# Another merge order for two token halves and a background weight chain in a four-block kernel

## The edit

The string is replaced by another with the same number of each character. The order within each of the three streams is untouched.

```diff
-MERGE = ("0101b01b00101b00bbbb1000bbb11000b1bb00b1010bbb1101b00111100b01b100b11b1b1bb011b0010bb11000b0010b1110"
-         "00b011b0b10b101101b10b01bb01b0b1b0110b11bb00b1010011101b0bb01b010bb10110b010b10b10b10001b10011110b00"
-         "10b10011b000101000101110101100101100101011001001001010111011111011101")
+MERGE = ("010b10b10011b0b100b11bb0001bbb1000bbbb100110101b01b001010b01b1b01b00b011b1b01bb0bbb010bb1bb010010000"
+         "1bb1110110111110b1b0b1b10100110b0b1b1bbb0b0110011101b0bb00110011b0101010bb1b0b101000b1bb00b001110100"
+         "b1011b001000011000101110101100110101001011001000100100101111111111101")
```

## The program it belongs to

```python
x = L0(x, cond)   # adaLN, causal attention (16 heads of 8), MLP with exact GELU
x = L1(x, cond)   # linear attention: softmax(q) @ (softmax_over_tokens(k)^T v), norm, SiLU, projection
x = L2(x, cond)   # adaLN, full attention, MLP with tanh GELU
x = L3(x, cond)   # ternary weights, 8-bit activations:

wq = clip(round(w / mean|w|), -1, 1) * mean|w|               # eleven weights, 4.7 MB in all
y  = quant8(rmsnorm(x)) @ wq.T                               # "bitlinear"
params = bitlinear chain of five on silu(cond)               # wa0, wa1, wa2, wa3, wa4
mx = layernorm(x) * (1 + scale) + shift                      # from params
i, f, g = bitlinear(mx, wi), sigmoid(bitlinear(mx, wf)), bitlinear(mx, wg)
h  = scan(f * h + silu(i) * (1 - f))
x += gate * bitlinear(rmsnorm(h) * silu(g), wo)
x += gate * bitlinear(silu(gate_half) * up_half, wm2)        # of bitlinear(mx2, wm1)
```

## Where the time went without the edit

| | before |
|---|---|
| median of three runs | 350.29 us (349.54 to 352.67) |
| span of the profiled execution | 347.1 us (no other time of this execution is on record) |
| TensorE matmul busy | 214.5 us (62%) |
| VectorE busy | 238.2 us (69%) |
| ScalarE busy | 145.8 us (42%) |
| GpSimd busy | 87.3 us (25%) |

### One profiled run, no edit

One profiled execution on the slowest core, in us unless ns is written; L12 is line 12 of the kernel. 1 busy time (PEld: TensorE's weight loads), 2 busy tenths in 40 slices (PEclk: granted clock), 3 DMA queues, 4 the chain that ended last, 5 costly groups with the idle time before them and its releaser, 6 DMA issues.

```text
span 347.1 us, 5938 instructions
## 1 busy us (share of the span) xinstructions
PE 214.5 (62%) x2241; PEld 129.5 (37%) x2243; DVE 238.2 (69%) x654; ACT 145.8 (42%) x331; POOL 87.3 (25%) x124
## 2 busy tenths in 40 slices
PE   2786976859874886637758857996642341224442
PEld 2644654444333665323445634442321220111221
DVE  5573348897659598696895955446679495785675
ACT  2064891133641221003043334477577554556652
POOL 8320009332211002152320001214052134052330
PEclk9995555555999576567685855597655555555555
DMA  8992000000000000000000000000000000000001
GB/s 268 462 318 76 2 1 2 2 3 0 1 0 0 2 0 0 3 0 2 2 2 2 5 0 2 1 0 0 0 0 1 2 0 1 0 1 0 0 0 60
DMA packets 3515, 10.58 MB, mean 30 GB/s; under 512 B 496, under 2 KB 2560, under 8 KB 3200
## 3 DMA queue, kind: packets, MB, share of 16 engines
q1 hardware_dynamic: 3168, 9.90, 7.9%
q10 hardware_dynamic: 288, 0.30, 0.3%
q0 software_dynamic: 32, 0.02, 0.0%
HBM read 9.69 MB, written 0.52 MB: 29 GB/s over the span
## 4 chain that ended last, share of the span: by engine, by line
DVE 18%; PE 14%; ACT 11%; issue 5%; POOL 3%; DVEq 0%; ACTq 0%
ACT w L618 3%; PE psA L1389 3%; ACT w3c L606 2%; PE psA L1245 2%; PE psD L1245 2%; PE psF L1296 2%; ACT pT L726 1%; DVE xn L1006 1%; DVE vbd L1202 1%; DVE mx L1145 1%; ACT w L601 1%; DVE smax L1052 1%; PE psA L1384 1%; ACT kbd L689 1%; POOL rms L497 1%
## 5 line engine op out<-in xcount | busy, mean ns | idle before, releaser
L495 POOL TENSOR_SCALAR veps<-mv 128x4 f32<-128x4 f32 x16 | 3.8, 235 | 129.3 <-DVE mv L770 129.3
L641 ACT ACTIVATE pr<-sub 128x512 f32<-128x512 f32 x16 | 9.9, 626 | 42.3 <-DVE sub L1056 42.3
L618 ACT ACTIVATE w<-vbd,const,afac 128x128 f32<-128x128 f32 x40 | 16.4, 483 | 9.8 <-DVE afac L1000 9.8
L518 POOL TENSOR_SCALAR w<-w,winv 128x768 f32<-128x768 f32 (+5 forms) x17 | 13.3, 800 | 27.2 <-DVE winv L941 27.2
L1389 PE MATMUL psA<-kbd,w 128*128 128x512 f32 x32 | 17.3, 693 | 0.0
L1482 PE MATMUL psD<-identb,kbd 128*128 128x128 bf16 x32 | 4.9, 308 | 19.6 <-DVE kbd L1227 19.6
L497 POOL TENSOR_TENSOR rstd<-veps,const 128x4 f32<-128x4 f32 x16 | 16.3, 1020 | 1.3
L505 POOL TENSOR_TENSOR xm<-xs,modB 128x512 f32<-128x512 f32 x10 | 10.9, 1094 | 21.4 <-DVE xs L1035 21.4
L1245 PE MATMUL psA<-const,xn 128*128 128x128 f32 x40 | 9.7, 388 | 10.2 <-DVE xn L779 10.2
L1085 DVE SCALAR_TENSOR_TENSOR qT<-psA,cols,raw 128x512 f32<-128x512 f32 x8 | 6.0, 750 | 14.5 <-PE psA L1389 7.8
L1245 PE MATMUL psA<-const,pr 128*128 128x128 f32 x48 | 11.8, 394 | 5.4 <-DVE pr L1181 3.9
(11 more groups left out here) (271 smaller groups left out, 650.2 us busy)
## 6 DMA issues: line engine op xcount, KB each, us to landing
w<-w_in SPq DMA_DIRECT2D x1, 4672.0 KB, 21.8
w<-w_in SPq DMA_DIRECT2D x1, 1152.0 KB, 9.7
w<-w_in SPq DMA_DIRECT2D x2, 384.0 KB, 6.0
w<-w_in SPq DMA_DIRECT2D x1, 768.0 KB, 6.9
rows<-rows_in SPq DMA_DIRECT2D x1, 768.0 KB, 24.7
X<-x_in SPq DMA_DIRECT2D x2, 256.0 KB, 4.4
out<-X SPq DMA_DIRECT2D x2, 256.0 KB, 2.3
arows<-arows_in SPq DMA_DIRECT2D x1, 504.0 KB, 23.6
```

Of the source, the lines that this page charges most:

```text
L518: nc.gpsimd.tensor_scalar(w3[:, at:at + n], w3[:, at:at + n], winv[:, w:w + 1], ROUND, ALU.mult, ALU.add)\
L618: last = nc.scalar.activation(zr3[3 * c + slot][:, t * P:(t + 1) * P], z3[3 * c + slot][:, t * P:(t + 1) * P], ACT.Identity, bias=C("round ...
```

## A guess before measuring

Only waits could move the time, with the opening bound by ScalarE's weight sums. The terms -4 - 1.4 + 2 + 0.4 = -3.0 us gave about 347; the stated prediction was 346.7 us, range 338 to 356.

## Timing with the edit

The edit cost 1.9% of the run time.

The kernel became slower: 356.45 us in the median of four runs (355.59 to 359.11) against 349.92 us before, a ratio of 1.0186 with a 95% interval of [1.0142, 1.0230], that is 6.5 us. The profiled execution's span is 354.1 us against 347.1. Medians here take in all runs, while ratios leave out those that took over 1.5% longer than the fastest of the same kernel.

A forecast was written before the change was run, and what follows sets the result against it.

The forecast's parts named there:

- Four microseconds back at the opening: Opening, ScalarE's weight sums: first sum ahead of half 0's scores, next four spread; 4 us back of about 5.2 idle.
- 1.4 us less: Middle: half 1's context steps between half 0's norm and apply hide GpSimd's 0.36 and 1.03 us; 1.4 us less.
- 2 us for five products of the weight chain: Weight chain: five products followed at once by their take, where two were; one took 1.90 us; 2 us more charged.
- 0.4 us at the end: End: half 0's last quantising step ahead of half 1's first up step; up to 2.3 us more, 0.4 charged.
- The strongest rival: Whole kernel: sums bring nothing, three exposed products cost 5.7 us, tail 2.3, less 1.4; about 357 us; no own chance.

## Review

### Why the prediction was wrong

The prediction was 346.7 us with a range of 338 to 356, faster more likely than slower (its own sum, 350.3 - 3.0, gives 347.3); 356.45 us were measured, 1.0186 of before. It took waits away at the opening and in the middle that the new order did not take away, and it put the wait that the order makes at the end at 0.4 us.

**The main cause.** Nearly no work was added, but the new order makes the two halves wait for one another more on engines that keep to their program. In the profile 7.1 us are lost: 4.1 are there when the fourth block starts its first products, since half 0 comes 5.7 us late out of the block before, and 3.0 come in behind them, nearly all just ahead of half 1's first up step (up0, the first product of the last MLP with its SiLU). Three places make these waits:

- In the first MLP, within the first 96 of the 269 steps, half 1's scaling, shift and first product (hid) now stand behind half 0's second product and add. TensorE is busy for 1.19 us of the 4 from 92 us on and begins half 1's hid at 1.2 GHz, and half 1 is 12.8 us late at its next norm. With the first 96 steps alone changed and the old order behind them the kernel was slower by 1.23% [0.69, 1.77], 4.3 us.
- In the linear attention, by step 130, half 0's apply stands behind half 1's context products, 4.3 us behind its norm, and half 0 ends it 13.3 us late. With the order changed from step 94 to step 200 alone the kernel was slower by 0.61% [0.20, 1.03], 2.1 us.
- In the last steps half 1's up0 stands behind two steps of half 0, the quantising and down product of its third tile (uq2) and the scaling of its fourth (um3). Between the two halves' SiLUs lie 5.75 us instead of 2.22, and some 2.8 us are lost. With the last 17 steps put back that distance was 3.91 us and half 1 gained 1.8 us in the trace; the times' intervals were too wide to show it.

The Trainium skill, "PSUM — Partial Sum Buffer", section "Engine vs sequencer instructions", says that the queues of ScalarE, VectorE and GpSimd are strictly first in, first out. The trace agrees: half 1's SiLU at 326.87 us follows half 0's um3 at 325.87.

**What is not settled** is how the 4.1 us divide among the first two places, and which exchange within the first 96 steps costs the time. With only the stretch from step 94 to 200 changed, the halves were 10.6 us late and 2.4 early at the end of the linear attention, against 13.3 and 0.2 late with the whole change; so with the first 96 steps changed too the halves are 2.7 and 2.6 us later there, less than the 4.3 that these steps cost alone. That suggests that part of the 4.3 is made at the joint, where the new order meets the old one; it is not shown, as the clock alone put two other traces 3.1 us apart. With the first 200 steps changed together the ratio was 0.9972 [0.9898, 1.0047], from three of ten runs, while the median of all ten was 351.95 us against 348.5: anything from nothing to 3.5 us. Within the first 96, the first attention alone cost 0.86% [0.36, 1.36] and the first MLP alone 0.89% [0.44, 1.35], 3 us each, and part of each is made at the joint too. Putting half 1's scaling and hid forward inside the new order did not bring the time back, it took 365.1 us. So the gap at 92 us is a wait that the trace shows, but it is not shown that this gap alone has a price.

Step by step:

1. *Four microseconds back at the opening, since the first weight sum stands earlier on ScalarE.* Wrong: none came back. The first sum started at 31.9 us in both traces: in both orders it stands behind the v step of half 1, whose copies started on ScalarE at 30.7 and 30.6 us, after it had idled for them for 3.09 us before and 6.27 after. The prediction looked at scores of half 0, which changed places with the sum, and not at what stood ahead of both. The last sum started 2.8 us later, as more scores stood between the sums; at half 0's first add this was gone (0.5 us early).
2. *1.4 us less, since half 1's ctx steps (the context products) fill the wait in half 0's norm.* The sign was wrong. The two GpSimd instructions it priced this by, at 234.95 and 235.39 us, belong to the norm at the entry to the fourth block; in the wait in question VectorE idled for 0.80 us only, as one of half 1's ctx steps filled the rest before the change too. Filling it with four products and four evictions put apply3 4.3 us behind the norm. At the end of the linear attention half 0 was 13.3 us late and half 1 only 0.2. Over half of half 0's delay was made up, as both halves ran in step afterwards: the order changed from step 94 to step 200 alone cost 0.61% [0.20, 1.03], 2.1 us.
3. *2 us for five products of the weight chain followed at once by the step that takes them out of PSUM.* Not what mattered, and priced by the wrong row: the product of 1.90 us is six matmul instructions on wa4 and was followed at once by its take before the change as well. The three newly exposed products are one instruction each, of 0.34 to 0.50 us. Two of those takes, slots 27 and 29, came 9.0 and 17.6 us earlier than before. The chain's last step was 8.8 us late in the end, for another reason: the last product and its take were placed behind the last scores of both halves.
4. *0.4 us at the end, as half 0's last quantising step moves ahead of half 1's first up step.* The mechanism was right, and its size wrong: some 2.8 us. The prediction had priced a full step at up to 2.3 us and credited nearly all of it back to half 0, whose last step is not on the path; and it did not count that uq2 moved ahead of up0 as well, and that half 1's lin4, which up0 needs, moved behind half 0's up3 (0.9 us or so of the 2.8).
5. *Not looked at:* the first MLP, where half 1 fell 12.8 us behind, and the entry to the fourth block. There half 0's weigh0 now waits for half 1's second MLP product, 2.4 us, and some 4 us of slack, in which half 0 used to wait for the spread parameters, absorbed part of 5.7 + 2.4.

The strongest rival was put at 357 us, close to what was measured, but that is luck for the greater part: it rests on 5.7 us for three exposed products that took 0.34 to 0.50 us each. Its other terms, no gain at the opening and 2.3 us more at the end, held.

### What to carry to other kernels

When several streams share in-order engines, judge a new merge order by the lag of each stream at its stage ends, and look first at what stands directly ahead of a moved step, on every engine that runs it. A wait is filled at no cost only by work that is shorter than the wait; a longer filler delays the stream it was meant to help. Such an order is worth what it is as a whole: the halves' new order with the background's old places took 388.9 us where both halves and background in their old places took some 350, and closing one gap inside the new order took 365.1 us where it had taken 356.5.

### What the runs showed of the hardware

TensorE's clock alone moves the time of such a kernel by half as much as the change did. Two kernels have the same first 200 steps; in their profiles the mean granted clock was 0.685 and 0.659, and TensorE was busy for 207.2 and 214.5 us. At half 1's first add (84.5 us) they stand within 0.1 us of one another. But from 80 to 84 us, with the same instructions in the same order, one was granted 0.93 and the other 0.50 (stretch, length; busy us and instructions of PE, weight loads, VectorE, ScalarE, GpSimd; granted clock, DMA share, GB/s):

```profile
80.00:84.00 4.00, 3.29 (x11) 1.50 (x12) 3.83 (x6) 1.37 (x2) 3.05 (x4) 0.93 0.00 2
```

```profile
80.00:84.00 4.00, 3.39 (x7) 1.92 (x8) 3.83 (x6) 0.53 (x1) 2.95 (x3) 0.50 0.01 2
```

Half 0's second product of the first MLP ended 1.55 us earlier in the first, and half 0 left the second MLP 3.1 us earlier. In the whole change the clock fell to 0.50 from 96 us on after TensorE had been busy for 1.19 of the 4 us before, and two of hid's matmul instructions took 2.07 us together where two had taken 1.02.
